# Scores of a windowed attention from packed stacks of 96 rows, with the keys' transfers issued by ScalarE

## The chip, the cores and the metric

The kernel runs on one core of a Trainium2 chip. The metric is device time in microseconds (us) of one execution, smaller is better. The core has five engines with queues of their own: TensorE (PE, matmuls), VectorE (DVE), ScalarE (ACT), GpSimd (POOL) and SyncE (SP, which here issues transfers). SP, ACT and POOL can each start DMA transfers. Engines wait for each other and for transfers by semaphores.

## The reference

The input x is 8 batches of 750 rows of 256 values. Three stages follow, each added to its input (the first replaces it):

```python
h = tok(x)                               # 32-tap causal filter, then two 256x256 products and biases: 8 x 751 x 256
h = h + attn(layernorm(h))               # 16 heads of 16, each row sees the last 64 rows
h = h + ffn(layernorm(h))                # 8 experts, the best 2 of each row, silu(g) * u, weighted by their probability

# attn:
scores  = einsum('bhsd,bhtd->bhst', q, k) * SCALE + window_mask     # (j <= i) & (j > i - 64)
weights = softmax(scores, axis=-1)
out     = einsum('bhst,bhtd->bhsd', weights, v)
```

All inputs and the output are float32. The attention's scores are the part that this case is about.

## The kernel before

Rows are padded to 768 per batch: 6 tiles of 128, 12 blocks of 64. A Python loop writes out nine turns (`turn(t)`, t = 0 to 8) for each engine; turn t works on the attention of batch t (its head) and on the end of batch t - 1 (its tail: output projection, second norm, router, scatter of the rows to the experts' slots in DRAM). Turn 0 has a head only, turn 8 a tail only. After the turns a second function, `experts`, takes 104 tiles of 128 rows through the experts; the change does not touch it.

**Precision.** Scores are computed with the fast float32 form of the matmul (fp32r), whose operands lose low bits. So queries and keys are split into a high and a low part (`q_split`; `k_high`, `k_low`), and a score is the sum of three products: high by high, high by low, low by high.

**A turn on PE.** The filter and its product (L989 to L1013), the tail's transposes and projection (L979, L1013), then the projections of queries, keys (L943, into `dve_bank`) and values (L943, into `act_bank`). Queries come as four chunks g: eight heads by half a batch, 384 rows, six blocks. ACT copies each result out as the high part (L607, L611), and DVE subtracts it from the result to get the low part (L788, L794). Keys go straight to `k_high` and `k_low`, 128 partitions of 8 heads by 16 values. Queries take one more step: SP copies them, head by head (L366, eight transfers per chunk), into `q_blocks`, where each head's 16 partitions have columns of their own and all else is zero, so that one matmul over 128 partitions gives the scores of eight heads at once. `q_blocks` has three slots for the four chunks, so the fourth waits until the first chunk's scores are done.

**Maxima.** For each of 24 blocks a "fill" computes rough scores (high by high alone): a mask matmul (L1025, 512 columns of bf16) and four matmuls of 128 columns (L1028), one for each pair of heads. DVE takes the maximum of each row (L809). After six fills DVE splits the maxima in two bf16 parts (L710 to L713), PE transposes them (L1038), ACT copies them (L592), and SP moves them (L374) into two rows of `qmask_and_max`, 6 KB each. Twelve fills run before the score loop ("early fills"), the other twelve inside it, at the units that the table `FILL_AT` names; `MAXIMA_AT` names the units after which the transposes of the third and fourth chunk stand.

**The score loop.** For each unit m of 24 (one block of 64 queries by eight heads, 128 keys): a mask matmul of 66 rows that also subtracts the maxima (L1047), three matmuls of 128 rows by 512 columns (L1051, L1052, L1053), an exponential on ACT (L587), and two units later eight small matmuls with the values (L1068). PE waits before the first unit of a chunk for that chunk's maxima (`max_placed`). DVE copies out results (L820) and works on the tail's routing in between; the order on each engine is the order in which the code stands.

**Queues.** SP's queue in a turn: the save of the tail's rows (L356), queries 0 and 1, the shifted copy of the values (L382, L383, after ACT's value copies), queries 2, maxima 0 and 1, queries 3, maxima 2 and 3. At the end SP loads the experts' first weights (L404), after the last unit and the last scatter, since their buffers overlap the attention's. POOL writes masks at the start (L443 to L497), computes powers for both norms (L503, L512), loads x, and scatters rows (L533). DVE ends a turn by waiting for the scatter of that turn.

```python
sp.wait_ge(probs_used, probs_before(B))
sp.wait_ge(scattered[1], (B - 1) * N_SCATTER)
sp.dma_start(shared["w_in"], w_in_t.rearrange("(c p) e n -> p c e n", p=P)).then_inc(w_in_loaded, 16)
```

## Time and profile before

| what | value |
|---|---|
| median of three runs | 1209.83 us (1207.06 to 1212.68) |
| the profiled execution | 1217.81 us |
| its span, first to last instruction | 1216.1 us |
| mean granted clock of PE | 0.92 |
| busy share of PE, DVE, ACT, POOL | 87%, 52%, 30%, 27% |
| DMA moved in all | 93.57 MB |

Durations are read from the profiled execution. A matmul's length in the timeline holds its pipeline, so the pace of PE is read from one start to the next. The granted clock is the share of full speed that PE was allowed: 1.00 is the upper of its two levels (2.4 GHz), 0.50 the lower (1.2 GHz), and a value between says how the stretch was shared.

### The profile page before, as it was taken

The numbers are of one execution on the slowest core, as the hardware profiler recorded it, in microseconds if no ns is written. First come the engines' busy times: TensorE is split into PE (matmuls) and PEld (weight loads), VectorE is DVE, ScalarE is ACT, GpSimd is POOL, SyncE is SP. The second block draws the span as 40 slices with busy tenths as digits, with TensorE's granted clock in tenths as the row PEclk, the third lists the DMA queues.
The fourth block names the chain that finished last, engine by engine and source line by source line (L and its number), as shares of the span: only waits on it lengthen the run. The fifth ranks groups of instructions, "written<-read, shape, count | busy, mean of one in ns | idle before, by whom it ended". The sixth has DMA issues, their size and how long they took to land. (4 is left out here: it accounts for less than half of the span.)

```text
span 1216.1 us, 23977 instructions
## 1 busy us (share of the span) xinstructions
PE 1052.4 (87%) x8061; PEld 808.9 (67%) x8125; DVE 630.9 (52%) x1655; ACT 360.6 (30%) x733; POOL 328.9 (27%) x287
## 2 busy tenths in 40 slices
PE   4688999999899899899899989985089999999990
PEld 3366776776677677678677667754067777887870
DVE  3743545365265355454536436533656666676650
ACT  4122223223232222222222323222133443443430
POOL 3400100400310310230040031031434555555541
PEclk9689989999899998998999999896589999999995
DMA  2220130140141132123114013119435566666547
GB/s 89 47 47 12 54 64 15 56 114 16 54 104 27 50 81 50 33 82 62 20 61 105 16 54 83 24 47 375 129 66 92 91 95 95 95 96 95 90 71 220
DMA packets 107058, 93.57 MB, mean 77 GB/s; under 512 B 63160, under 2 KB 100160, under 8 KB 106072
## 3 DMA queue, kind: packets, MB, share of 16 engines
q1 hardware_dynamic: 83600, 53.00, 18.1%
q0 software_dynamic: 22016, 37.85, 15.8%
q10 hardware_dynamic: 1360, 1.58, 0.4%
q8 instruction: 57, 0.93, 0.4%
q14 instruction: 25, 0.20, 0.1%
HBM read 37.28 MB, written 42.15 MB: 65 GB/s over the span
## 5 line engine op out<-in xcount | busy, mean ns | idle before, releaser
L533 POOL DMA_INDIRECT x_slots<-xn,slot_now x96 | 96.2, 1002 | 405.0 <-DVE slot_now L764 374.1
L1285 POOL DMA_INDIRECT sums<-y,rows x104 | 161.8, 1556 | 146.0 <-DVE y L1346 111.9
L587 ACT ACTIVATE probs<-act_bank 128x512 f32<-128x512 f32 x192 | 114.7, 597 | 270.6 <-PE act_bank L1053 270.6
L809 DVE TENSOR_REDUCE neg_max<-dve_bank 128x4 f32<-128x512 f32 x192 | 126.4, 689 | 131.9 <-PE dve_bank L1028 131.0
L1028 PE MATMUL dve_bank<-k_high,q_blocks 128*128 128x128 f32 x768 | 137.5, 315 | 0.0
L1051 PE MATMUL act_bank<-q_blocks,k_high 128*128 128x512 f32 x192 | 124.7, 649 | 0.0
L1028 PEld LDWEIGHTS dve_bank<-k_high,q_blocks 128*128 128x128 f32 x768 | 120.3, 199 | 5.6
L1409 PE MATMUL y_bank<-x_h_xn,prod_t 128*128 x416 | 107.9, 383 | 0.0
L1047 PE MATMUL act_bank<-qmask_and_max,query_mask 66*128 66x512 bf16 x192 | 81.9, 427 | 26.5 <-DMA qmask_and_max<-max_t 26.4
L1402 PE MATMUL in_bank<-w_in_high,rows_high 128*128 x208 | 92.6, 445 | 3.7 <-issue 3.4
L820 DVE COPY out_t<-out_bank 128x256 f32<-128x256 f32 x96 | 40.6, 423 | 103.9 <-PE out_bank L1068 103.9
L943 PE MATMUL dve_bank<-xnt,wqkv_sb 128*128 128x384 f32 (+2 forms) x256 | 87.6, 502 | 6.1 <-ACT xnt L581 6.1
L1326 DVE TENSOR_TENSOR hid<-in_bank,biases 128x512 f32<-128x512 f32 x104 | 71.9, 692 | 38.7 <-PE in_bank L1402 38.5
L1402 PE MATMUL in_bank<-w_in_high,rows_low 128*128 x208 | 83.6, 402 | 0.0
L1402 PE MATMUL in_bank<-w_in_low,rows_high 128*128 x208 | 83.4, 401 | 0.0
L1053 PE MATMUL act_bank<-q_blocks,k_low 128*128 128x512 f32 x192 | 83.1, 433 | 0.0
L1052 PE MATMUL act_bank<-q_blocks,k_high 128*128 128x512 f32 x192 | 83.1, 433 | 0.0
L1346 DVE SCALAR_TENSOR_TENSOR y<-biases,rows,y_bank 128x256 f32<-128x256 f32 x104 | 50.0, 480 | 58.4 <-PE y_bank L1409 58.4
L1305 ACT COPY prod_t<-turn_bank 128x256 f32<-128x256 f32 x104 | 38.7, 373 | 138.4 <-PE turn_bank L1428 138.4
L943 PEld LDWEIGHTS dve_bank<-xnt,wqkv_sb 128*128 128x128 f32 x256 | 49.2, 195 | 43.4 <-issue 18.0
L1409 PEld LDWEIGHTS y_bank<-x_h_xn,prod_t 128*128 128x128 f32 x416 | 71.8, 193 | 5.6
L1386 PE MATMUL row_bank<-ident,rows 128*128 128x128 f32 x208 | 40.9, 279 | 34.4 <-DMA rows<-x_slots 34.1
(189 smaller groups left out, 1739.4 us busy)
## 6 DMA issues: line engine op xcount, KB each, us to landing
rows<-x_slots SPq DMA_DIRECT2D x104, 129.0 KB, 2.5
q_blocks<-q_split SPq DMA_DIRECT2D x256, 48.0 KB, 2.4
sums<-h_kept SPq DMA_DIRECT2D x8, 768.0 KB, 3.7
out<-sums SPq DMA_DIRECT2D x8, 736.0 KB
x_h_xn<-in_x POOLq DMA_DIRECT2D x8, 640.0 KB, 5.0
w_in_staged<-in_w_in_t SPq DMA_DIRECT2D x1, 4096.0 KB, 21.5
v_b<-v_a SPq DMA_DIRECT2D x8, 408.0 KB, 3.9
v_b<-v_a SPq DMA_DIRECT2D x8, 340.0 KB, 5.2
```

Source lines behind the costliest of these rows:

```text
L533: pool.indirect_dma_start(out=x_slots, out_offset=bass.IndirectOffsetOnAxis(ap=slot_now[:, k, i:i + 1], axis=0), in_=xn2[:, i, :], in_offs ...
L587: act.activation(probs[:, m % 3, :, :], bank.rearrange("p (h q) -> p h q", h=HC), ACT.Exp).then_inc(act_copied, 1)
L809: dve.tensor_reduce(neg_max[:, g, j * PAIRS:(j + 1) * PAIRS], bank.rearrange("p (a k) -> p a k", a=PAIRS), AX.X, ALU.max, negate=True).the ...
L943: last = pe.matmul(out, stationary(c), moving(c), start=(c == 0), stop=(c == DC - 1))
L1028: last = pe.matmul(bk[:, pair * P:(pair + 1) * P], q_blocks[:, g % SLOTS, 0, j, 2 * pair:2 * pair + 2, :].rearrange("p a q -> p (a q)"), k ...
L1047: pe.matmul(bk, query_mask[:, min(n, 1), :], qmask_and_max[:, g % 2, j * HC * W:(j + 1) * HC * W], start=True, stop=False)
L1051: pe.matmul(bk, k_high[:, c, keys], queries[0], start=False, stop=False)
L1052: pe.matmul(bk, k_high[:, c, keys], queries[1], start=False, stop=False)
L1053: pe.matmul(bk, k_low[:, c, keys], queries[0], start=False, stop=True).then_inc(act_filled, 1)
L1285: pool.indirect_dma_start(out=sums, out_offset=bass.IndirectOffsetOnAxis(ap=rows[:, k, D + 1:D + 2].bitcast(mybir.dt.uint32), axis=0), in_ ...
L1402: last = pe.matmul(in_bank[:, k % 2, :], r[:, k % 2, c, :], w[:, c, bass.ds(e, 1), :], start=(n == 0), stop=(n == len(parts) - 1))
L1409: last = pe.matmul(y_bank[:, k % 2, 0:D], prod_t[:, k % 2, c, :], w_out_sb[:, c, bass.ds(e, 1), :], start=(c == 0), stop=(c == DC - 1))
```

## The change

Each pair of heads gets a stack of its own. `q_stack` has, for every chunk, block and pair, 96 rows: 48 for each head of the pair, which are its 16 values three times (high, high, low); `k_stack` has the same 96 rows for the keys (low, high, high), 32 partitions of `k_split` spread over 96. One matmul over 96 rows now sums all three products. A 97th row holds ones on the key side and the negative maxima on the query side, so the maxima come in with the same matmul. A score unit becomes a mask matmul (L1028 of the changed kernel) and four matmuls of 97 rows by 128 columns (L1031); fills use the same stacks (L1011), 96 rows. What else moves:

- ACT writes two copies of the high part (keys L593, queries L598), DVE the low part; keys are projected before queries.
- The keys now need transfers: per turn eight, one for each pair and half of the heads, from ACT's own queue, behind the query copies and ahead of the value copies.
- Queries take 48 rows per head and not 16; there is a place for all four chunks, so no chunk waits for a slot.
- Maxima stay float32: no split on DVE, one transfer per chunk and not two, which SP writes to the 97th row.
- The late fills stand at units 0 to 11 and the transposes of the third and fourth maxima at units 7 and 13.
- The mask tile `qmask_and_max` and its set-up on POOL go; ACT and DVE zero the stacks and set the row of ones in turn 0.
- Buffers overlap otherwise: the experts' first weights wait only for the transfers of keys and queries of the last turn. DVE waits for the scatter before the second norm of the next turn, not at a turn's end.

```diff
-FILL_AT = {1: 12, 2: 13, 3: 14, 4: 15, 5: 16, 6: 17, 11: 18, 12: 19, 13: 20, 14: 21, 15: 22, 16: 23}
-MAXIMA_AT = {8: 2, 17: 3}
+FILL_AT = {m: EARLY_FILLS + m for m in range(2 * STEPS)}
+MAXIMA_AT = {7: 2, 13: 3}
...
                 def place_queries(g):
                     sp.wait_ge(dve_copied, dve_has(t, "query", g))
                     for a in range(HC):
-                        sp.dma_start(q_blocks[a * HD:(a + 1) * HD, g % SLOTS, :, :, a, :].rearrange(
-                                         "p l j q -> p (l j) q").bitcast(F32),
...
+                        row = PACK // 2 * (a % 2)
+                        sp.dma_start(q_stack[row:row + PACK // 2, g, :, a // 2, a % 2, :].bitcast(F32),
+                                     q_split[a * HD:(a + 1) * HD, g, :, :].bitcast(F32)).then_inc(q_placed[g], 16)
...
-            sp.wait_ge(probs_used, probs_before(B))
-            sp.wait_ge(scattered[1], (B - 1) * N_SCATTER)
+            for c in range(DC):
+                sp.wait_ge(k_placed[c], B * N_KEYS)
+            for g in range(CHUNKS):
+                sp.wait_ge(q_placed[g], B * N_PLACE)
...
-                pool.memset(qmask_and_max[0:W, :, :], 1.0).then_inc(pool_chain, 1)
...
+                def place_keys(c):
+                    act.wait_ge(dve_copied, dve_has(t, "key", 2 * c + 1))
+                    for pair in range(PAIRS):
+                        act.dma_start(k_stack[0:PACK, c, pair, W:KP].bitcast(F32),
+                                     k_split[2 * HD * pair:2 * HD * (pair + 1), c, :, :].bitcast(F32)
+                                     ).then_inc(k_placed[c], 16)
...
                     if j == 0:
+                        pe.wait_ge(k_placed[c], (t + 1) * N_KEYS)
                         pe.wait_ge(q_placed[g], (t + 1) * N_PLACE)
...
-                    pe.matmul(bk, k_high[:, c, keys], queries[0], start=False, stop=False)
-                    pe.matmul(bk, k_high[:, c, keys], queries[1], start=False, stop=False)
-                    pe.matmul(bk, k_low[:, c, keys], queries[0], start=False, stop=True).then_inc(act_filled, 1)
+                    for pair in range(PAIRS):
+                        last = pe.matmul(bk[:, pair * P:(pair + 1) * P], k_stack[0:PACK + 1, c, pair, n * W:n * W + P],
+                                         q_stack[0:PACK + 1, g, j, pair, :, :].rearrange("p a q -> p (a q)"),
+                                         start=False, stop=(pair == PAIRS - 1), skip_group_check=True)
+                    last.then_inc(act_filled, 1)
```

PE around unit 17 before (out<-in by the program's names; in brackets what an instruction waits for):

```order
L1047 MATMUL act_bank<-qmask_and_max,query_mask 128x512 [waits act_copied]
L1051 MATMUL act_bank<-q_blocks,k_high 128x512
L1052 MATMUL act_bank<-q_blocks,k_high 128x512
L1053 MATMUL act_bank<-q_blocks,k_low 128x512
L1068 MATMUL out_bank<-probs,v_a 17x64 [waits act_copied]
L1068 MATMUL out_bank<-probs,v_a 17x64 x7
L1038 MATMUL act_bank<-ident_b,max_parts 48x128 [waits parts_ready,act_copied]
L1047 MATMUL act_bank<-qmask_and_max,query_mask 128x512 [waits act_copied,max_placed_3]
```

and in the changed kernel, from the transpose behind unit 13 on (a unit is now an L1028 and four L1031, the last fill stands at unit 11):

```order
L1020 MATMUL act_bank<-ident,neg_max 24x128 [waits act_copied,dve_copied]
L1028 MATMUL act_bank<-query_pick,query_mask 128x512 [waits act_copied]
L1031 MATMUL act_bank<-q_stack,k_stack 128x128 x4
L1049 MATMUL out_bank<-probs,v_b 17x64 [waits out_copied,act_copied]
L1049 MATMUL out_bank<-probs,v_b 17x64 x7
L1060 MATMUL dve_bank<-ident,out_t 128x128 [waits dve_copied,out_copied]
L1060 MATMUL dve_bank<-ident,out_t 128x128 x3
```

The transpose of the fourth maxima stood right ahead of unit 18, which waits for them (`max_placed_3`); now units 14 to 17 stand between, and a unit has four narrow matmuls where it had three wide ones.

ACT in a steady turn before, from the query copies to the transposes' copies:

```order
L607 ACTIVATE q_split<-dve_bank 128x384 [waits dve_filled] x4
L611 CAST k_high<-dve_bank 128x512 [waits dve_filled] x2
L611 CAST k_high<-dve_bank 128x2x256 [waits dve_filled]
L614 COPY v_a<-act_bank 128x32x16 [waits act_filled] x3
L581 COPY st<-act_bank 128x512 [waits act_filled] x2
```

and in the changed kernel:

```order
L593 CAST k_split<-dve_bank 128x2x384 [waits dve_filled] x4
L598 ACTIVATE q_split<-dve_bank 128x768 [waits dve_filled] x4
L575 DMA k_stack<-k_split 96x1x768 [waits dve_copied,probs_used]
L575 DMA k_stack<-k_split 96x1x768 x3
L575 DMA k_stack<-k_split 96x1x768 [waits dve_copied]
L575 DMA k_stack<-k_split 96x1x768 x3
L608 COPY v_a<-act_bank 128x32x16 [waits act_filled] x3
L559 COPY st<-act_bank 128x512 [waits act_filled] x2
```

Keys and queries have changed places, and eight issues stand between the query copies and the value copies.

SP in a steady turn of the changed kernel (before, two chunks, the shift, a third chunk and four transfers of maxima came in this order, and the fourth chunk behind them):

```order
L359 DMA q_stack<-q_split 48x6x64 [waits dve_copied,probs_used]
L359 DMA q_stack<-q_split 48x6x64 x7
L359 DMA q_stack<-q_split 48x6x64 [waits dve_copied]
L359 DMA q_stack<-q_split 48x6x64 x7
L371 DMA v_b<-v_a 64x1632 [waits act_copied]
L372 DMA v_b<-v_a 64x1360
L359 DMA q_stack<-q_split 48x6x64 [waits dve_copied]
L359 DMA q_stack<-q_split 48x6x64 x7
L364 DMA q_stack<-max_t 1x24x128 [waits act_copied]
L359 DMA q_stack<-q_split 48x6x64 [waits dve_copied]
L359 DMA q_stack<-q_split 48x6x64 x7
L364 DMA q_stack<-max_t 1x24x128 [waits act_copied] x3
```

The fourth chunk has moved between the first maxima and the other three.

## Rows read from the trace of the kernel before

**Rows 1.** the page, parts 1 and 5: busy times; maxima on DVE.

```profile
PE 1052.4 (87%) x8061; PEld 808.9 (67%) x8125; DVE 630.9 (52%) x1655; ACT 360.6 (30%) x733; POOL 328.9 (27%) x287
...
L809 DVE TENSOR_REDUCE neg_max<-dve_bank 128x4 f32<-128x512 f32 x192 | 126.4, 689 | 131.9 <-PE dve_bank L1028 131.0
```

**Rows 2.** timeline of PE (start us, length us, [idle before]), t = 4.

```profile
440.89 10.59 PE L943 MATMUL dve_bank<-xnt,wqkv_sb 128*128 128x384 f32 x32 [0.78 <-ACT xnt L581]
...
457.86 0.74 PE L1028 MATMUL dve_bank<-k_high,q_blocks 128*128 128x128 f32 x4
...
470.00 0.59 PE L1047 MATMUL act_bank<-qmask_and_max,query_mask 66*128 66x512 bf16 x1
```

**Rows 3.** the same view: two fills, one bare score unit.

```profile
458.45 0.39 PE L1025 MATMUL dve_bank<-key_mask,query_pick 128*128 128x512 bf16 x1
...
459.07 0.39 PE L1025 MATMUL dve_bank<-key_mask,query_pick 128*128 128x512 bf16 x1
...
512.75 0.39 PE L1047 MATMUL act_bank<-qmask_and_max,query_mask 66*128 66x512 bf16 x1
...
513.77 0.42 PE L1068 MATMUL out_bank<-probs,v_b 128*17 128x64 f32 x16
514.12 0.39 PE L1047 MATMUL act_bank<-qmask_and_max,query_mask 66*128 66x512 bf16 x1
```

**Rows 4.** the same view: a transpose of maxima, units 18 and 19.

```profile
505.26 0.23 PE L1038 MATMUL act_bank<-ident_b,max_parts 128*48 128x128 bf16 x1
508.53 0.39 PE L1047 MATMUL act_bank<-qmask_and_max,query_mask 66*128 66x512 bf16 x1 [3.04 <-DMA qmask_and_max<-max_t]
...
510.67 0.61 PE L1047 MATMUL act_bank<-qmask_and_max,query_mask 66*128 66x512 bf16 x1
```

**Rows 5.** windows of t = 4 (last: clock, DMA share, GB/s): the loop.

```profile
470.00:505.30 35.30, 35.30 (x409) 24.85 (x415) 17.78 (x64) 10.86 (x20) 0.00 (x0) 0.93 0.08 13
508.60:522.00 13.40, 12.23 (x167) 7.85 (x168) 3.13 (x9) 3.58 (x6) 8.51 (x10) 0.87 0.26 91
```

**Rows 6.** timeline of POOL: the next turn's first step.

```profile
534.28 1.37 POOL L503 TENSOR_TENSOR rstd<-var_eps,half_neg 128x6 f32<-128x6 f32 x1 [9.48 <-DVE var_eps L700]
```

**Rows 7.** timelines of DVE and POOL: the norm at t = 0 and 4.

```profile
28.72 14.91 DVE L706 TENSOR_SCALAR x_h_xn<-x_h_xn,moments,rstd 128x256 f32<-128x256 f32 x6 [1.49 <-POOL rstd L503]
...
35.91 6.19 POOL L471 TENSOR_SCALAR_AFFINE_SELECT qmask_and_max<-qmask_and_max 64x3072 bf16<-64x3072 bf16 x2
...
436.88 2.28 DVE L706 TENSOR_SCALAR x_h_xn<-x_h_xn,moments,rstd 128x256 f32<-128x256 f32 x6 [1.49 <-POOL rstd L503]
```

**Rows 8.** timelines of PE, ACT, DVE: the passage to the experts.

```profile
837.30 5.29 PE L943 MATMUL out_bank<-rt_sb,st 128*128 128x8 f32 x24 [0.68 <-ACT st L581]
...
845.11 2.94 ACT L568 CAST w_in_high<-w_in_staged 128x1024 fp32r<-128x1024 f32 x3 [7.86 <-DMA w_in_staged<-in_w_in_t]
...
849.60 0.20 DVE L717 COPY logits<-out_bank 128x48 f32<-128x48 f32 x1
```

**Rows 9.** DMA issues: out<-in, queue, count, KB each, us to landing.

```profile
q_blocks<-q_split SPq DMA_DIRECT2D x256, 48.0 KB, 2.4
...
v_b<-v_a SPq DMA_DIRECT2D x8, 408.0 KB, 3.9
v_b<-v_a SPq DMA_DIRECT2D x8, 340.0 KB, 5.2
```

**Rows 10.** timelines of ACT and SP, t = 4: query copies and transfers.

```profile
446.35 0.49 ACT L607 ACTIVATE q_split<-dve_bank 128x384 fp32r<-128x384 f32 x1 [0.80 <-PE dve_bank L943]
...
444.41 10.78 SPq L366 DMA_DIRECT2D q_blocks<-q_split  x16
```

**Rows 11.** windows: queries alone; shift and queries; weights from DRAM.

```profile
449.00:455.00 6.00, 6.00 (x28) 4.96 (x27) 3.78 (x9) 1.79 (x4) 0.00 (x0) 1.00 0.44 73
458.50:462.50 4.00, 4.00 (x34) 3.82 (x33) 3.82 (x7) 0.25 (x1) 0.00 (x0) 1.00 0.93 208
823.00:846.00 23.00, 13.19 (x59) 11.45 (x57) 7.38 (x26) 2.65 (x4) 1.75 (x2) 0.72 0.99 401
```

More of the change, by code:

```diff
@@ L62 @@
 DVE_ORDER = ([("h", k) for k in range(3)] + [("proj", k) for k in range(3)]
-             + [("query", g) for g in range(CHUNKS)] + [("key", k) for k in range(3)]
+             + [("key", k) for k in range(CHUNKS)] + [("query", g) for g in range(CHUNKS)]
              + [("max", f) for f in range(EARLY_FILLS)])
@@ L638, in turn @@
                     act.wait_ge(q_placed[g], (t + 1) * N_PLACE)
-                    act.wait_ge(max_placed[g], (t + 1) * N_MAX)
+                    act.wait_ge(max_placed[g], (t + 1) * 16)
+                for c in range(DC):
+                    act.wait_ge(k_placed[c], (t + 1) * N_KEYS)
                 act.wait_ge(v_shifted, (t + 1) * 32)
@@ L784, in turn @@
                 if has_head:
+                    for k in range(CHUNKS):
+                        c, half = divmod(k, 2)
+                        cols = slice(half * HALF, (half + 1) * HALF)
+                        bank = fill("key", k)
+                        dve.wait_ge(k_rounded, t * CHUNKS + k + 1)
+                        dve.tensor_tensor(k_split[:, c, 0, cols], bank[:, 0:HALF], k_split[:, c, 1, cols],
+                                          ALU.subtract).then_inc(dve_copied, 1)
                     for g in range(CHUNKS):
@@ L787, in turn @@
                         dve.wait_ge(q_rounded, t * CHUNKS + g + 1)
-                        dve.scalar_tensor_tensor(q_split[:, g, 1, :], bank[:, 0:HALF], SCALE, q_split[:, g, 0, :],
+                        dve.scalar_tensor_tensor(q_split[:, g, 2, :], bank[:, 0:HALF], SCALE, q_split[:, g, 0, :],
                                                  ALU.mult, ALU.subtract).then_inc(dve_copied, 1)
-                    for k in range(3):
-                        bank = fill("key", k)
-                        dve.wait_ge(k_rounded, t * 3 + k + 1)
-                        d, s = thirds(k_low, bank, W)[k]
-                        dve.tensor_tensor(d, s, thirds(k_high, bank, W)[k][0], ALU.subtract).then_inc(dve_copied, 1)
                 if has_tail:
+                    for k in range(K):
+                        dve.wait_ge(scattered[k], (t - 1) * N_SCATTER)
                     norm_rows(h2, xn2_cols, 1, t - 1)
@@ L954, in project_keys @@
                 def project_keys():
-                    def weight(c, m):
-                        return wqkv_sb[:, c, D + m * P:D + (m + 1) * P]
-                    for k in range(3):
-                        bk = dve_open("key", k)
-                        if k < 2:
-                            last = product(bk[:, 0:512], lambda c: weight(c, k), lambda c: xnt[:, c, 0:512])
-                        else:
-                            for m in range(2):
-                                last = product(bk[:, m * 256:(m + 1) * 256], lambda c: weight(c, m),
-                                               lambda c: xnt[:, c, 512:SP_])
+                    for k in range(CHUNKS):
+                        m, half = divmod(k, 2)
+                        last = product(dve_open("key", k)[:, 0:HALF], lambda c: wqkv_sb[:, c, D + m * P:D + (m + 1) * P],
+                                       lambda c: xnt[:, c, half * HALF:(half + 1) * HALF])
                         last.then_inc(dve_filled, 1)
@@ L1044, in scores @@
                     if j == 0:
-                        pe.wait_ge(max_placed[g], (t + 1) * N_MAX)
+                        pe.wait_ge(max_placed[g], (t + 1) * 16)
                     bk = act_open("scores", m)
-                    pe.matmul(bk, query_mask[:, min(n, 1), :], qmask_and_max[:, g % 2, j * HC * W:(j + 1) * HC * W],
-                              start=True, stop=False)
-                    keys = slice(n * W, n * W + P)
-                    queries = [q_blocks[:, g % SLOTS, part, j, :, :].rearrange("p a q -> p (a q)") for part in range(2)]
-                    pe.matmul(bk, k_high[:, c, keys], queries[0], start=False, stop=False)
-                    pe.matmul(bk, k_high[:, c, keys], queries[1], start=False, stop=False)
-                    pe.matmul(bk, k_low[:, c, keys], queries[0], start=False, stop=True).then_inc(act_filled, 1)
+                    pe.matmul(bk, query_mask[:, min(n, 1), :], query_pick[:, :, :].rearrange("p a q -> p (a q)"),
+                              start=True, stop=False, skip_group_check=True)
+                    for pair in range(PAIRS):
[3 more added lines that the diff above has]
+                    last.then_inc(act_filled, 1)
                 def values(m):
```

213 lines of the change are left out of this document (98 added, 115 removed).

## The prediction

> **What bounds the kernel now.** The busy line of the page comes first [rows 1]: PE is busy 87% of the span, every other engine half of it or less. The reader is to see from it that work taken off PE is worth its own length, as long as no new wait takes its place. Next the order of time on PE in one steady turn (the fifth, t = 4). It has a front, in which queries, keys and values are projected, and a loop of 24 score units. In the front PE runs from 440.89 without a gap to the twelve early fills of the maxima (L1025 and L1028), which start at 457.86; the loop starts at 470.00 [rows 2]. In the loop a score unit (one L1047, then L1051 to L1053) takes 512.75 to 513.77, 1.02 us, and the values another 0.35, together 1.37 us; a fill of the maxima, one mask matmul and four of 128 columns, takes 458.45 to 459.07, 0.62 us [rows 3]. In the same view stands the one long gap of the loop: before unit 18 PE waits 3.04 us for a transfer of maxima, and the two units behind it take 2.14 and 2.08 us, not 1.37 [rows 4]; the windows give a granted clock of 0.87 from there to the turn's end and 0.93 before it, where the first units are slow too, so part of either stretch runs at the lower of the two levels [rows 5]. Last, the beginning of the program (t = 0) and the passage from the last turn to the experts, where PE waits for others.
>
> **The change part by part.** The sum is against the profiled execution, 1217.81 us (span 1216.1); the three timed runs have a median of 1209.83, 8 us less, and I take the same difference off both.
>
> *Score units.* L1051 to L1053 and L1047 become one mask matmul and four matmuls with 97 rows, 128 weights and 128 columns: the shape of a fill but for the row count. The trace has no matmul of 97 rows. L1047 has 66 and the fills have 128; I take the fill's 0.62 us. So 1.02 − 0.62 = 0.40 us, 24 units × 8 turns = 192 times: 76.8 us. The bounds are 0.62 (the fill) and 1.02 (no gain, if four weight loads filled the unit). Will DVE or ACT be late instead? DVE is busy 17.8 and ACT 10.9 of the 35.3 us from unit 0 to unit 17 [rows 5]; the change brings all twelve late fills into units 0 to 11, and such a unit still takes PE 0.62 + 0.35 + 0.62 = 1.59 us against 0.69 us for a maximum on DVE [rows 1], and a bare unit 0.97. Neither engine decides.
>
> *The wait at unit 18.* The last maxima are now transposed at unit 13, not 17, so four units of 0.97 us, an out-transpose and the ranks lie between them and unit 18; the old way took 508.53 − 505.26 = 3.27 us. The wait (8 × 3.04) and the slow units behind it (8 × (2.14 + 2.08 − 2 × 1.37) = 8 × 1.48) go: 36.1 us. POOL is next in line: its scatters end at 534.28 − 9.48 = 524.8, and it then idles until the next turn needs it [rows 6]. From unit 16 on the turn gets some 7.7 us shorter, so it still fits, by under 2 us.
>
> *The beginning.* POOL's set-up of the removed mask tile (a memset and two selects, the latter alone 6.19 us) lies beside DVE's norm of the first batch, which takes 14.91 us there and 2.28 in a steady turn [rows 7]. Gone: 12.6 us at most, 0 at least if something else slows it; POOL keeps a few short set-ups, so 10.5.
>
> *The passage to the experts.* SP issues the load of the experts' weights (L404) only after the last turn, and ACT waits for it until 845.11; DVE splits three weights before it comes to the logits at 849.60, which PE had ready at 842.6 [rows 8]. In the new order SP issues the load after the last maxima, some 10 us before the turn's end. That brings 849.6 − 842.8 = 6.8, and a little over 1 us since POOL's scatters no longer share the engines with it: 8 (bounds 0 and 10).
>
> *What is added in the front.* Before, keys reached PE by copies alone; now 8 transfers of 288 KB (96 rows of 3 KB) per turn do it, and the 32 of the queries grow from 48 to 72 KB in the same 256 B pieces (the sizes of before are in [rows 9]). ACT copies twice the columns: 384 cost 0.49 us [rows 10], so 768 at most 0.98; PE takes 10.59 / 8 = 1.3 us to fill a bank [rows 2], which hides it. In ACT's queue the eight key issues (SP's queries take 10.78 / 16 = 0.67 us each [rows 10]) stand ahead of the value copies; behind those wait PE's transposes for the router, 1 us late, and SP's shift of the values. The order in a turn: keys first, so the first queries are ready at about 440.9 + 5 × 1.3 + 1.5 = 448.9, 4.5 us later than SP starts them now; ACT issues keys from 452.4. Before unit 0, SP's queue must move three chunks of queries (1.77 MB), the shift (0.77 MB) and the first maxima, ACT's the keys (2.36 MB). How fast? The row that is nearest is 458.5 to 462.5, where the shift and queries share the engines: 208 GB/s at a share of 0.93, so 224 when full; the slow bound is queries alone, 73 GB/s, the fast one the load from DRAM, 401 [rows 11]. Up to 452.4 queries move 72 KB per issue, 0.37 MB. The other 4.53 MB at 224 GB/s take 20.2 us, to 472.6; issue, landing and use of the maxima take 3 more: unit 0 starts at 475.5, not 470.0. With this wait PE falls to its lower clock in the early fills and the routing: 1 us more. So 6.5 us in each of seven turns, and 4 in the first turn, where PE already waits for maxima: 49.5 us. The bounds per turn are 1 (everything lands in time) and 21.6 (keys at 73 GB/s: 32.3 us from 452.4, then 6.9 for six fills and the routing).
>
> The Trainium skill, "DMA: Bandwidth & Descriptors", section "Issuing engines are not separate DMA queues", speaks against the part of the change that gives the keys to ScalarE: transfers started by different engines run on the same 16 DMA engines and interleave, so a second issuer saves issue time alone. The share of 0.93 with one issuer agrees as far as it goes; no row shows two. By that rule the keys add to the queries, as summed here; without it the front would lose about 1 us and the time would be that of the first rival.
>
> Together: 76.8 + 36.1 + 10.5 + 8 − 49.5 = 81.9 us, 1217.8 to 1136 in a profiled execution, 1128 as the runs go.
>
> **The rivals.** *All transfers hidden.* The front then loses 1 us per turn: 131.4 − 8 = 123 us, 1086. For it speaks that DMA is nearly idle in the rest of the turn and at 0.44 while queries go alone; against it that 4.9 MB have to land in some 21 us. *Keys behind queries.* If both queues share the engines evenly, the second half of the keys lands only at about 471, six fills and the routing follow, and unit 0 starts near 478 with the clock down for longer: 10.5 us per turn, 131.4 − 77.5 = 54, 1156; with less overlap up to 1190. Against it: long pieces should get the greater part of the bytes. *Slower.* One mechanism: the key transfers themselves, each reading only 32 partitions, run at the rate of the queries. Unit 0 then waits on them at every turn. The gain is used up at 131.4 / 8 = 16.4 us per turn, which means about 87 GB/s for the keys; at 73 GB/s the time is 1209.8 − 131.4 + 7 × 21.6 + 15 = about 1245. For it speaks the row of 73 GB/s, against it that queries are there held by their issue (0.65 us each at a share of 0.44). *The unit is no shorter*, because four weight loads fill it: then 36.1 + 18.5 − 49.5 = 5, 1205. The fills' own 0.62 us, with the same four loads, speak against that.
>
> **How the numbers follow.** The forecast, 1128, has 0.55 for 1105 to 1150; hidden transfers 0.17; keys behind queries 0.19; no shorter unit 0.03; slower 0.06. The range 1088 to 1175 takes in nearly all of the first rival, more than half of the second, and leaves out the rest, some 0.18. What a measurement can tell from no change is 0.5%, 6 us either side. Faster by more than that: 0.91; within it 0.03; slower 0.06.
>
> **What would show it.** In the profile after: units of about 0.62 us between two value groups; no DMA wait before unit 18; DVE's first norm under 5 us; the logits of the last turn no longer behind the split. In the front a wait of PE for the keys or queries before the seventh early fill, or for the first maxima before unit 0, at a DMA share near 1 from 452 to 472; some 6 us between where unit 0 starts now and then, counted from the first projection (29.1 us now). The forecast is wrong if a unit takes over 0.75 us, if that start moves by less than 2 or more than 10 us, or if ACT stands in its issues so long that PE waits for the value copies.

## The result and the profile after

The changed kernel takes 1345.74 us (median of 4 runs, 1332.84 to 1355.72), the kernel before, in runs beside it, 1211.26 (1207.06 to 1213.37): a ratio of 1.108, 95% interval 1.0969 to 1.119. (Ratios and their intervals leave out executions over 1.5% above the fastest of their kernel; medians take all.) Forecast were 1128 us, so the sign was wrong. The profiled execution took 1352.44 us with a span of 1350.7; its mean granted clock was 0.773, against 0.920 before.

The busy line of the page answers to [rows 1]. PE has the same share, 87%, but of a longer span: the change took matmul columns away and PE is busy 116 us longer.

```profile
PE 1168.6 (87%) x8221; PEld 971.1 (72%) x8317; DVE 612.4 (45%) x1565; ACT 384.5 (28%) x741; POOL 318.6 (24%) x282
```

The timeline of PE in the same turn (t = 4) answers to [rows 2]. The columns are start, length, engine, line, operation, and in brackets the idle time before it with what ended it.

```profile
498.14 10.59 PE L931 MATMUL dve_bank<-xnt,wqkv_sb 128*128 128x384 f32 x32 [0.78 <-ACT xnt L559]
508.57 5.34 PE L931 MATMUL act_bank<-wqkv_sb,xnt 128*128 128x256 f32 x24
521.33 2.82 PE L960 MATMUL act_bank<-ident,xn 128*128 128x128 f32 x12 [7.42 <-ACT v_a L608]
524.01 1.31 PE L1011 MATMUL dve_bank<-k_stack,q_stack 96*128 96x128 f32 x4
525.12 0.65 PE L1007 MATMUL dve_bank<-key_mask,query_pick 128*128 128x512 bf16 x1
...
543.62 0.59 PE L1028 MATMUL act_bank<-query_pick,query_mask 128*128 128x512 bf16 x1
```

Unit 0 starts 45.5 us after the first projection, not 29.1, and the rows name a new wait: 7.42 us for the value copies. ACT's timeline shows what holds them: eight issues of key transfers take 11.82 us, 1.48 each, and the copies stand behind them, in the place where [rows 10] show ACT free.

```profile
508.77 0.81 ACT L598 ACTIVATE q_split<-dve_bank 128x768 fp32r<-128x768 f32 x1 [0.48 <-PE dve_bank L931]
508.83 11.82 ACTq L575 DMA_DIRECT2D k_stack<-k_split  x8
520.69 1.57 ACT L608 COPY v_a<-act_bank 128x512 f32<-128x512 f32 x3 [11.11 <-issue]
```

The windows answer to [rows 5]: start and end, length, busy time of PE, PEld, DVE, ACT and POOL with the count of instructions, and last the granted clock, the DMA share and GB/s. The reader is to see the clock: 1.00 in the projections, 0.70 in the gap, 0.50 in the early fills and in the loop up to 582.6, although PE has no idle time there (39.00 of 39.00 us). Only the end of the loop runs at the upper level.

```profile
498.10:513.90 15.80, 15.76 (x56) 10.56 (x56) 9.16 (x28) 6.44 (x8) 2.80 (x2) 1.00 0.52 126
513.90:521.30 7.40, 0.01 (x1) 0.00 (x0) 0.00 (x0) 0.61 (x2) 0.00 (x0) 0.70 0.98 209
521.30:543.60 22.30, 22.27 (x96) 21.08 (x99) 8.30 (x12) 3.23 (x7) 0.00 (x0) 0.50 0.69 131
543.60:582.60 39.00, 39.00 (x305) 33.19 (x312) 14.62 (x50) 8.26 (x15) 0.00 (x0) 0.50 0.02 3
584.50:599.70 15.20, 14.08 (x271) 11.51 (x272) 5.86 (x19) 6.39 (x12) 5.98 (x6) 0.98 0.16 56
```

At that end a bare unit can be read at the upper clock, as in [rows 3]: mask at 589.93, values at 590.64, the next mask at 591.00. A unit is 0.71 us, and 1.07 with the values (before: 1.02 and 1.37).

```profile
589.93 0.39 PE L1028 MATMUL act_bank<-query_pick,query_mask 128*128 128x512 bf16 x1
...
590.64 0.42 PE L1049 MATMUL out_bank<-probs,v_b 128*17 128x64 f32 x16
591.00 0.39 PE L1028 MATMUL act_bank<-query_pick,query_mask 128*128 128x512 bf16 x1
```

Turns 3 to 7 look like t = 4 in the front (45.1 to 45.5 us up to unit 0). In t = 1 and 2 the clock comes back behind the router's transposes, the early fills run at 1.00, and unit 0 starts 38.9 and 38.2 us after the first projection; behind the routing the clock falls again. So every loop, also that of turn 0, starts at 0.50. Here t = 1, from the early fills on; its loop stays low up to its last microseconds and takes 64.3 us.

```profile
175.60:185.60 10.00, 9.16 (x77) 8.80 (x76) 7.67 (x14) 0.58 (x3) 0.00 (x0) 1.00 0.81 152
185.80:247.10 61.30, 60.67 (x534) 50.53 (x545) 18.99 (x64) 14.25 (x25) 6.34 (x8) 0.50 0.11 25
```

The turn t = 4 in parts, from such starts (us; the two experiments further on stand beside it):

| | filter to first projection | first projection to unit 0 | unit 0 to next filter | turn |
|---|---|---|---|---|
| before | 18.1 | 29.1 | 51.6 | 98.8 |
| after | 18.1 | 45.5 | 56.1 | 119.6 |
| e5_wide_burst | 18.1 | 50.5 | 37.6 | 106.1 |
| e14_both14 | 18.1 | 36.8 | 37.5 | 92.4 |

Two smaller places. DVE's first norm of [rows 7] fell from 14.91 to 2.87 us. In the passage to the experts ([rows 8]) the logits no longer stand behind the split, but the last norm waits for the scatters, so that the logits come 31.5 us after the last output transpose (957.66), as before (31.7).

```profile
28.31 2.87 DVE L700 TENSOR_SCALAR x_h_xn<-x_h_xn,moments,rstd 128x256 f32<-128x256 f32 x6 [1.49 <-POOL rstd L479]
...
979.50 2.03 DVE L700 TENSOR_SCALAR xn<-h_kept,moments,rstd 128x256 f32<-128x256 f32 x6 [9.28 <-DMA x_slots<-xn,slot_now]
989.13 0.21 DVE L705 COPY logits<-out_bank 128x48 f32<-128x48 f32 x1 [0.91 <-PE out_bank L931]
```

### The profile page after: what moved, and what is told of

It is laid out like the page before. It is cut to its first block and busy times, and to the rows that moved or that the text cites. A ratio compares the mean times of both kernels' runs of the same rounds, so it can differ in the third digit from the quotient of the medians.

```text
span 1350.7 us, 24284 instructions
## 1 busy us (share of the span) xinstructions
PE 1168.6 (87%) x8221; PEld 971.1 (72%) x8317; DVE 612.4 (45%) x1565; ACT 384.5 (28%) x741; POOL 318.6 (24%) x282
## 5 line engine op out<-in xcount | busy, mean ns | idle before, releaser
L801 DVE TENSOR_REDUCE neg_max<-dve_bank 128x4 f32<-128x512 f32 x192 | 131.7, 692 | 276.2 <-PE dve_bank L1011 276.2
L1011 PE MATMUL dve_bank<-k_stack,q_stack 96*128 96x128 f32 x768 | 229.9, 459 | 6.0 <-DMA q_stack<-q_split 6.0
L1031 PE MATMUL act_bank<-q_stack,k_stack 97*128 97x128 f32 x768 | 211.2, 415 | 0.0
L1011 PEld LDWEIGHTS dve_bank<-k_stack,q_stack 96*128 96x128 f32 x768 | 198.9, 317 | 16.7
L1031 PEld LDWEIGHTS act_bank<-q_stack,k_stack 97*128 97x128 f32 x768 | 177.4, 283 | 14.9
L1028 PE MATMUL act_bank<-query_pick,query_mask 128*128 128x512 bf16 x160 | 91.2, 570 | 3.5 <-DMA q_stack<-max_t 3.5
L931 PE MATMUL dve_bank<-xnt,wqkv_sb 128*128 128x384 f32 x256 | 87.5, 501 | 6.1 <-ACT xnt L559 6.1
L931 PEld LDWEIGHTS dve_bank<-xnt,wqkv_sb 128*128 128x128 f32 x256 | 49.3, 195 | 41.5 <-ACT xnt L559 8.2
L960 PE MATMUL act_bank<-ident,xn 128*128 128x128 f32 x96 | 22.8, 427 | 64.5 <-ACT v_a L608 50.9
L1007 PE MATMUL dve_bank<-key_mask,query_pick 128*128 128x512 bf16 x129 | 77.0, 597 | 0.7 <-issue 0.7
```

Of the source, the lines that this page charges most:

```text
L801: dve.tensor_reduce(neg_max[:, g, j * PAIRS:(j + 1) * PAIRS], bank.rearrange("p (a k) -> p a k", a=PAIRS), AX.X, ALU.max, negate=True).the ...
L931: last = pe.matmul(out, stationary(c), moving(c), start=(c == 0), stop=(c == DC - 1))
L1007: pe.matmul(bk, query_pick[:, 0:2, :].rearrange("p a q -> p (a q)"), key_mask[:, min(n, 1), :, :].rearrange("p a k -> p (a k)"), start=Tru ...
L1011: last = pe.matmul(bk[:, pair * P:(pair + 1) * P], q_stack[0:PACK, g, j, pair, :, :].rearrange("p a q -> p (a q)"), k_stack[0:PACK, c, pai ...
L1028: pe.matmul(bk, query_mask[:, min(n, 1), :], query_pick[:, :, :].rearrange("p a q -> p (a q)"), start=True, stop=False, skip_group_check=True)
L1031: last = pe.matmul(bk[:, pair * P:(pair + 1) * P], k_stack[0:PACK + 1, c, pair, n * W:n * W + P], q_stack[0:PACK + 1, g, j, pair, :, :].re ...
```

## The experiments

Each ratio is against the kernel before, run beside it. In the diffs WIDE stands for one matmul of the key mask, `pe.matmul(bk, query_pick[:, 0:2], key_mask[:, 0], start=True, stop=True)`, 512 columns, into the bank of the next late fill, which that fill overwrites.

The first four ask what the gap, the issuer and the bytes are worth (theory A: the gap is the cause).

**e1_keys_by_sp.**

```diff
-                    place_keys(0)            # ScalarE, ahead of the value copies
-                    place_keys(1)
+                place_keys(0)                # SyncE
                 place_queries(0)
+                place_keys(1)
                 place_queries(1)
```

> The changed kernel, but SyncE issues the eight key transfers of a turn (keys of chunk parity 0, queries 0, keys of parity 1, queries 1), so that ScalarE's value copies stand behind no issue. Theory A (ScalarE's issues make PE wait 7.4 us, this drops the granted clock to 0.50, and the mix of fills, values and narrow units does not bring it back until the late fills end): PE's wait at the router's transposes goes, but a wait of some 5 us for transfers comes at the seventh early fill; where that is short the clock stays at 1.00; 1230 to 1300 us. Rival B (the narrow units cannot hold the clock, gap or no gap): clock 0.50 in the loop of every turn, 1320 to 1350. Rival C (the bytes are the loss): unit 0 starts as late as in the changed kernel, 41 to 45 us after the first projection, 1320 to 1350.

1350.55 us, 1.114 (1.109 to 1.119). The value copies are in time and unit 0 starts 40.3 us after the first projection, 5 earlier, but a wait of 6.83 us for queries stands at the seventh early fill, and the loop is at 0.50. A's range is missed; the time lies at the upper end of the one that B and C share.

```profile
513.34 0.58 PE L1004 MATMUL dve_bank<-key_mask,query_pick 128*128 128x512 bf16 x1 [6.83 <-issue]
```

**e2_keys_once.**

```diff
-                    place_keys(0)
-                    place_keys(1)
+                    if not has_tail:
+                        place_keys(0)
+                        place_keys(1)
```

> The changed kernel with the key transfers made in the first turn alone; the later turns score against the keys of the first batch, so this part of the computation is left out. No issue on ScalarE and half the bytes in seven turns. Theory A: no gap, the clock stays at 1.00, a turn takes 88 to 92 us, 1080 to 1130 us. Rival B: the loop runs at 0.50 all the same, some 20 us more per turn, 1210 to 1290. Rival C: as A, 1080 to 1130 (this run does not tell A from C).

1276.24 us, 1.0505 (1.0436 to 1.0574): B's range. No key transfer, no gap, twelve fills at the upper clock; then 1.99 us of waiting for the first maxima, behind the routing, and the next 39 us at 0.50 with PE busy throughout. The bytes and the gap are worth some 70 us; the loop's loss remains without them. Whether the wait or the routing ahead of it drops the clock here, the run does not tell.

```profile
490.43 0.61 PE L1029 MATMUL act_bank<-query_pick,query_mask 128*128 128x512 bf16 x1 [1.99 <-DMA q_stack<-max_t]
```

```profile
469.00:488.00 19.00, 18.50 (x125) 16.54 (x125) 11.35 (x21) 5.63 (x11) 1.46 (x1) 1.00 0.73 128
490.40:529.40 39.00, 38.97 (x304) 33.18 (x311) 14.00 (x47) 8.02 (x14) 0.00 (x0) 0.50 0.11 17
```

**e3_warm_gap.**

```diff
                         project_values(i)
+                    for _ in range(34): WIDE
```

> The changed kernel with 34 mask matmuls of 512 columns (bf16, 0.22 us each at the upper clock, 7.3 us together) on PE between the value projections and the router's transposes, where PE waits for ScalarE. Key transfers and issues are left as they are. Theory A: the clock stays at 1.00 through the wait, fills take 0.62 us, and the loop 37 to 42 us in place of 56; a turn shrinks by 15 to 25 us, 1160 to 1230 us in all, unless a wait for transfers drops the clock afterwards. Rival B: the clock falls in the loop all the same, over 1310. Rival C: no change, 1330 to 1350, since the transfers end when they did.

1330.33 us, 1.0924 (1.085 to 1.0999): in B's range and at the edge of C's, with A's exception in the rows. The clock is held through the gap, falls behind a later wait of 2.56 us for queries (t = 4; in four other turns only in the routing), and stays down in the loop.

```profile
511.90:519.30 7.40, 7.29 (x33) 3.14 (x32) 0.00 (x0) 0.58 (x2) 0.00 (x0) 1.00 0.92 216
519.40:527.30 7.90, 5.35 (x41) 4.92 (x43) 3.83 (x6) 2.35 (x5) 0.00 (x0) 1.00 0.86 186
538.90:570.00 31.10, 31.10 (x246) 26.43 (x251) 12.13 (x45) 6.85 (x13) 0.00 (x0) 0.50 0.02 4
```

**e4_before_gap.**

```diff
+                    for n in range(4):       # ScalarE, kernel before, ahead of the value copies
+                        act.copy(probs[...], zero[...])
```

> The kernel before, with four copies of 1536 columns on ScalarE (some 1.7 us each, 7 us together) ahead of the value copies of each turn, so that PE has the same gap ahead of the router's transposes, with wide units and no further transfer. Theory A: the clock drops to 0.50 in the gap, the early fills and the routing run slow (7 to 10 us more), and the wide units bring it back within a few units; 14 to 22 us per turn, 1320 to 1390 us. If a gap costs only its own length: 5 to 7 us per turn, 1250 to 1270. If the clock stays low through the whole loop with wide units too: over 30 us per turn, 1450 or more.

1239.07 us, 1.0224 (1.0174 to 1.0273): under all three ranges, since the copies took 5.99 us and PE waited only 2.00; so it says nothing of a gap of 7. But its rows, and those of before read again, show the point that all of this hangs on: both fall to 0.50 in the routing or right behind it in each of the steady turns that I read (five of before, four of e4), and are back at 1.00 within 8 us, in units with 512-column products. Here the kernel before, t = 4, routing, units 0 to 2, and the rest up to unit 18:

```profile
463.50:470.00 6.50, 6.11 (x42) 5.74 (x42) 3.73 (x9) 0.52 (x2) 0.00 (x0) 0.84 0.25 41
470.00:474.60 4.60, 4.60 (x14) 3.10 (x14) 0.62 (x3) 1.44 (x3) 0.00 (x0) 0.50 0.01 1
474.60:505.30 30.70, 30.70 (x396) 21.75 (x402) 17.16 (x61) 9.42 (x17) 0.00 (x0) 1.00 0.09 15
```

So theory A fell, and D took its place: waits and the routing drop the clock in both kernels; the old units bring it back, the packed ones do not, though they run on at the upper clock once it is there.

**e5_wide_burst.**

```diff
+                for _ in range(16): WIDE     # between the routing and unit 0
                 for m in range(SCORES + 2):
```

> The changed kernel with 16 mask matmuls of 512 columns (bf16) on PE between the routing and unit 0; nothing else. New theory D (waits and the routing's 8-column matmuls drop the clock in both kernels; before, the 512-column units bring it back within 5 us, the narrow units with their fills do not, but they hold it once it is up): 16 matmuls cost 5 to 7 us per turn, the clock is back at 1.00 by unit 0 and stays, the loop takes 37 to 42 us in place of 56; 8 to 13 us less per turn, 1240 to 1285 us. Rival B (narrow units can neither restore nor hold it): the clock falls again behind the burst, the loop still takes 50 to 56 us, 1370 to 1400. Rival E (the clock needs the front's waits to be gone): as B.

1234.66 us, 1.0178 (1.013 to 1.0226): D, a little below its range. Gap, transfers and issues are those of the changed kernel (the front is at 0.50), and 111 us are gone:

```profile
459.80:482.00 22.20, 22.20 (x96) 21.00 (x99) 8.29 (x12) 3.18 (x7) 0.00 (x0) 0.50 0.71 135
482.00:487.40 5.40, 5.40 (x17) 2.12 (x18) 0.62 (x3) 0.24 (x1) 0.00 (x0) 0.63 0.00 1
487.50:524.90 37.40, 36.28 (x592) 31.03 (x601) 20.15 (x68) 14.80 (x26) 5.97 (x6) 1.00 0.07 24
```

**e6_sparse_fills.**

```diff
-FILL_AT = {m: EARLY_FILLS + m for m in range(2 * STEPS)}
-MAXIMA_AT = {7: 2, 13: 3}
+FILL_AT = {1: 12, ..., 6: 17, 11: 18, ..., 16: 23}
+MAXIMA_AT = {8: 2, 17: 3}
```

> The changed kernel with the tables of the kernel before for the late fills and the maxima (fills at units 1 to 6 and 11 to 16, maxima at 8 and 17). Theory D, if it is the fills between the units that keep the clock down: it comes back in the bare units 7 to 10, and holds or falls again at 11; the loop gets 6 to 14 us shorter, less 3 us for the wait at unit 18 that comes back: 1270 to 1330 us. If the narrow units themselves keep it down while fills have no part in it, the clock stays at 0.50 to the end: 1360 to 1400. If the end of the low stretch in the changed kernel is a matter of time passed since the gap: no change of where it ends, 1350 to 1370.

1373.75 us, 1.1356 (1.1274 to 1.1438): not the fills. The bare units stay at 0.50 (first row), and the clock comes back amid fills, 2.5 us after the third set of output transposes (that set ended at 468.91, the rise is at 471.4).

```profile
446.30:454.80 8.50, 8.50 (x89) 6.80 (x90) 3.42 (x22) 2.64 (x5) 0.00 (x0) 0.50 0.02 3
454.80:470.60 15.80, 15.80 (x133) 13.28 (x134) 5.66 (x12) 2.87 (x5) 0.00 (x0) 0.50 0.01 1
471.60:477.00 5.40, 3.34 (x62) 2.72 (x61) 2.65 (x9) 1.41 (x3) 0.93 (x1) 1.00 0.01 2
```

**e7_sp_burst** (e1 and e5 together).

> Keys issued by SyncE as in e1_keys_by_sp, and the burst of 16 mask matmuls ahead of unit 0. Theory D: as e5_wide_burst but with the front of e1: 1235 to 1290 us. Rival B: 1370 to 1400.

1223.46 us, 1.0093 (1.0057 to 1.0129): below the range given; D.

**e8_wide_units.**

```diff
-                    pe.matmul(bk, query_mask[...], query_pick[...], start=True, stop=False)
+                    for _ in range(3 if m < 6 else 1):
+                        pe.matmul(bk, query_mask[...], query_pick[...], start=True, stop=False)
```

> The changed kernel with each of the units 0 to 5 opened by three mask matmuls of 512 columns instead of one (twelve more per turn, 0.22 us each at the upper clock). Theory D: units of four 512-column sweeps, as wide as before, bring the clock back within 5 units, and the narrow ones hold it after that; the loop takes 40 to 45 us, 1245 to 1300. Rival B: the clock falls again from unit 6 on: 1320 to 1370. If width has no part in it, the clock stays at 0.50 and each of the 12 costs 0.43: 1345 + 8 * 5 = 1385.

1263.84 us, 1.037 (1.0305 to 1.0435): D. With two mask matmuls more in a unit the low stretch of the loop lasts 15 us, not 39, and the packed units behind run at 1.00.

```profile
493.20:507.50 14.30, 14.30 (x79) 10.76 (x82) 2.50 (x4) 2.39 (x4) 0.00 (x0) 0.50 0.28 43
510.40:540.00 29.60, 28.80 (x496) 24.08 (x503) 16.70 (x63) 11.82 (x21) 5.96 (x6) 1.00 0.08 26
```

**e9_reorder** to **e11_both** look for a faster version, on e1.

```diff
                 for f in range(EARLY_FILLS):
+                    if f == STEPS:
+                        ...                  # routing and first maxima's transpose moved here
+                        for _ in range(18): WIDE   # e10, e11; none in e9
                     block_scores(f)
+                for _ in range(12): WIDE     # e9: 12, e10: 0, e11: 8, e14: 14
...
+                    act.dma_start(q_stack[PACK:PACK + 1, ...], max_t[:, g, :])   # ScalarE, was SyncE
```

> Built on e7_sp_burst: the routing and the first maxima's transpose are moved ahead of the seventh early fill (they fill the wait for keys and queries there), ScalarE issues each transfer of maxima right behind its copy, so that it no longer stands behind eight query issues on SyncE, and the burst ahead of unit 0 has 12 mask matmuls. Theory D with the wait at the seventh fill still there: the clock falls in that wait, fills 6 to 11 run at 0.50, the burst brings it back; unit 0 starts 7 to 10 us earlier than in e7, 1145 to 1175 us. If it is the bytes that bound the front (rival C): unit 0 starts no more than 3 us earlier, 1200 to 1225.

1180.85 us, 0.9754 (0.9724 to 0.9784): faster than before, 6 above the range. In t = 4 unit 0 starts 42.1 us after the first projection, in e7 46.8: 5 earlier, not 7 to 10.

> As e9_reorder, but the wide matmuls (18) stand in the wait ahead of the seventh early fill instead of ahead of unit 0. Theory D: the clock does not fall in that wait, the fills behind it take 0.62 us, and with no later wait over 2 us it stays at 1.00 through the loop: 1120 to 1160 us. If any shorter wait ahead of unit 0 drops the clock, narrow units do not bring it back: 1250 to 1290. Which of the two it is tells whether holding or restoring the clock is what counts.

1253.0 us, 1.0312 (1.0257 to 1.0368): the second branch. The clock is held up to unit 0, falls in a wait of 2.29 us for queries behind it, and then the loop runs at 0.50. So it goes in t = 2 to 7, with waits of 1.62 to 2.39 us in that place. In t = 1 no such wait stands there, and the same loop runs at 1.00 and takes 37.6 us: one kernel shows both levels, and what differs on PE is the wait.

```profile
470.74 0.59 PE L999 MATMUL dve_bank<-key_mask,query_pick 128*128 128x512 bf16 x1 [2.29 <-issue]
```

The loops of t = 1 and t = 4:

```profile
161.70:199.20 37.50, 36.32 (x603) 31.07 (x602) 20.48 (x70) 15.18 (x28) 5.93 (x6) 1.00 0.17 39
470.80:510.70 39.90, 39.90 (x329) 33.67 (x329) 14.80 (x50) 8.02 (x14) 0.00 (x0) 0.50 0.09 15
```

> As e10_hold with 8 mask matmuls more ahead of unit 0. Theory D: the surest form; 1130 to 1165 us: below the kernel before. Rival C: 1200 to 1225.

1158.38 us, but 1139.88 to 1187.55 in four runs, too wide for an interval.

**e12_late_load** (e7 with the load of the experts' weights behind the last scatters again).

> e7_sp_burst with the load of the experts' weights issued as in the kernel before, behind the last turn and its second scatter. If the early load is what holds the last scatters back and so makes the last norm wait 9.28 us: that wait falls under 3 us, but ScalarE's split and the logits wait for the load again; from the last turn's end to the logits 28 to 31 us as in both kernels, total within 4 us of e7. If the early load was worth the 8 us of the prediction: 8 us slower than e7, 1231.

1230.71 us, 1.0158 (1.0132 to 1.0184), 7 more than e7. The last norm waits 1.94 us, not 8.94, but the logits come 39.0 us after the last output transpose (827.60), in e7 32.4 (825.45):

```profile
842.10 2.03 DVE L699 TENSOR_SCALAR xn<-h_kept,moments,rstd 128x256 f32<-128x256 f32 x6 [1.94 <-POOL rstd L499]
866.56 0.20 DVE L704 COPY logits<-out_bank 128x48 f32<-128x48 f32 x1
```

The next six ask which matmuls bring the clock back. All but e14 and e15 are the changed kernel with another burst in e5's place.

**e13_narrow_burst.**

```diff
+                    for pair in range(PAIRS):      # 16 times
+                        pe.matmul(bk[...], q_stack[0:PACK, 1, 0, pair], k_stack[0:PACK, 1, pair, W:W + P],
+                                  start=True, stop=True)
```

> The changed kernel with 64 matmuls of 128 columns and 96 rows (the products of a fill, their result never read) between the routing and unit 0: as many columns as the burst of e5_wide_burst, in narrow pieces. If width is what brings the clock back: it stays at 0.50, the 64 cost about 12 us per turn, 1420 to 1450 us. If any unbroken stretch of matmuls does it: as e5, 1235 to 1270.

1439.96 us, 1.1899 (1.1839 to 1.196): the clock does not come back, in the burst or in the loop (the 0.53 is the end of a stretch at 1.00 that began in the early fills). So the delay that a burst makes is not what brings the clock back in e5.

```profile
574.90:587.70 12.80, 12.80 (x65) 12.80 (x64) 0.62 (x3) 0.24 (x1) 0.00 (x0) 0.53 0.31 48
587.80:620.00 32.20, 32.20 (x256) 27.36 (x255) 11.51 (x42) 6.82 (x12) 0.00 (x0) 0.50 0.01 2
```

**e14_both14** (e11 with 14 WIDE ahead of unit 0).

> e11_both with 14 mask matmuls ahead of unit 0 in place of 8. If the spread of e11 is turns in which 8 were too few: every turn has its loop at 1.00, the spread goes below 10 us, 1140 to 1155. If it is something else (the transfers): the spread stays and the median rises by the 6 matmuls, 1158 + 8 * 1.3 = 1168.

1151.11 us (1149.13 to 1153.28), 0.9483 (0.9459 to 0.9507): the first branch, and the fastest version with a narrow spread. The loop of t = 4:

```profile
537.70:575.20 37.50, 36.38 (x603) 31.13 (x602) 20.15 (x68) 14.81 (x26) 5.98 (x6) 1.00 0.15 37
```

**e15_before_burst** (the kernel before with e5's burst).

> The kernel before with the 16 mask matmuls between its routing and unit 0. If its wide units bring the clock back by themselves, the burst saves at most the 3 slow units of some turns (2 us) and costs 3.5 to 5: 1215 to 1240 us. If the kernel before also loses whole stretches of the loop to the low clock: under 1200.

1238.54 us, 1.0197 (1.0171 to 1.0223): the kernel before needs no help; the burst only costs, some 3 us per turn. The loop of t = 4 gets 2.2 us shorter (487.31 to 536.77, 49.5 us, not 51.6), since its first units are no longer slow.

**e16_turn_burst.**

```diff
+                for n in range(40):
+                    pe.transpose(bk[:, n % 4 * P:(n % 4 + 1) * P], ident[:, :], ident[:, :])
```

> The changed kernel with forty transposes (128 rows, 128 columns, f32, of the identity; result never read) between the routing and unit 0, 0.27 us each at the lower clock. If only 512-column matmuls bring the clock back: it stays at 0.50 and the forty cost 9 to 11 us per turn, 1415 to 1440 us. If transposes do it, as their place just ahead of the rise in the low loops suggests: the clock is back by unit 0, the loop takes 37 to 38 us, 1345 - 8 * 18.6 + 8 * 8 = about 1260.

1218.59 us (10 runs), 1.0032 (1.0001 to 1.0064): the clock comes back behind 128-column matmuls too, so the width of e13's was not what they lacked. The time is 41 us under the forecast, which had taken every front at the lower clock: in six of the seven turns from t = 1 on the clock comes back behind the router's transposes, and unit 0 starts 41.5 to 45.0 us after the first projection; in the seventh (t = 3) it does not, and that takes 51.3. First row the burst, second the loop:

```profile
477.20:480.00 2.80, 2.80 (x18) 2.80 (x18) 0.62 (x3) 0.24 (x1) 0.00 (x0) 0.59 0.53 80
483.40:500.00 16.60, 16.60 (x234) 14.66 (x232) 10.95 (x42) 6.23 (x11) 0.00 (x0) 1.00 0.04 8
```

**e17_rows96_burst** (WIDE on `query_pick[0:96]` and `key_mask[0:96]`) and **e18_narrow128_burst** (each WIDE cut in four of 128 columns).

> e5_wide_burst with its 16 mask matmuls of 512 columns cut to the first 96 of 128 rows (their result is never read). If it is the number of rows that decides whether the clock comes back (96 rows do not, 128 do): the loop stays at 0.50 and the 16 cost 7 us: 1345 + 8 * 7 = 1400 us. If the 512 columns decide: as e5, 1235 to 1260.

1234.59 us, 1.0181 (1.0132 to 1.0231): comes back.

> e5_wide_burst with each mask matmul cut in four of 128 columns (bf16, 128 rows, 64 per turn). If the number of rows decides: the clock comes back as in e5 and e16, 1220 to 1275 us. If narrow matmuls of this kind do not do it (so that the f32 of e16's transposes did): 0.50 in the loop, 1400 to 1440.

1227.69 us, 1.0101 (1.0034 to 1.0168): comes back. So neither 96 rows nor 128 columns by itself is it. What also sets e13's products apart is their type (fp32r) and their weight loads: 190 ns at the least and 333 in the median, against 95 and 112 for e18's and 139 and 142 for e16's. Which of these it is, or the rows and columns together, stays open.

```profile
L1139 PEld LDWEIGHTS dve_bank<-k_stack,q_stack x512: 190/333/338, 72.3 to 972.7; 96*128 96x128 f32 x171
```

## Why the prediction was wrong

*The step that failed* is the clock's price in the paragraph on the front: "With this wait PE falls to its lower clock in the early fills and the routing: 1 us more". In the front of t = 4 it cost 9 us: twelve fills at 1.20 instead of 0.62 are 7.0, the router's transposes at 2.82 instead of 1.5 another 1.3, the routing some 0.7. That holds for t = 3 to 7; in t = 1 and 2, where the clock came back in the early fills, it cost some 3. And the sum had no term at all for the loop, where it cost most: 56.1 us, against 37.6 in e5, whose loop differs by nothing but the clock that it starts with; 18.5 per turn. With 1 us per front forecast, that is about 8 × 18.5 + 5 × 8 + 2 × 2 = 192 us, of a miss of 1352 − 1136 = 216. Most of the rest are the gap of 7.4 us, where 5.5 were forecast for late transfers (13 us over seven turns), and the 8 us of the passage. [rows 5] had the warning: 0.93 up to unit 18, with slow units at the start. I read it as a stretch that runs low, and did not ask which instructions stood between the fall and the rise. They were the 512-column products that the change removes. That putting 512-column matmuls back raises the clock is shown (e5, e8); which of their properties does it stays open (e13, e16 to e18).

*Score units.* 0.71 us at the upper clock, not 0.62: 0.31 × 192 = 59 us, not 76.8, which is 2.2 us less per loop. The slow units at the loop's start in before were not in the sum; where the clock is up they go too, and e15 prices them at 2.2 us per loop. So e5's loop of 37.6 us is 14.0 under 51.6, and the sum's two terms for the loop were (76.8 + 36.1) / 8 = 14.1: that they agree is luck, since one error makes up for the other.

*The wait at unit 18* is gone; PE's waits for maxima in the changed kernel are two, at unit 0, 3.5 us in all. POOL still idles 3.61 us ahead of its first step in the next turn ([rows 6]: 9.48), so it did not become the bound.

*The front's transfers.* 209 GB/s at a share of 0.98 stood for the 224 forecast; that part was near. The value copies "1 us late" were 7.4 late, because an issue took ACT 1.48 us, not SyncE's 0.67 of [rows 10]; that was named as a sign of a wrong forecast. But e1 takes this wait away, meets another in its place, and its time is that of the changed kernel within the spread of either. The Trainium skill, "DMA: Bandwidth & Descriptors", section "Issuing engines are not separate DMA queues", says that a second issuer saves issue time alone. The runs agree: where the clock is brought back in both, the kernel with one issuer (e7, 1223.46 us) is not slower than the one with two (e5, 1234.66).

*The beginning* gave 45.56 − 33.24 = 12.3 us up to the first projection, 10.5 forecast. *The passage* (whose first term is 7.0 by [rows 8], 849.60 − 837.30 − 5.29, not 6.8) gave nothing between the two kernels, but the early load is worth what was forecast: 7 us in e12 against 8. That the shorter end of the turn leaves the scatters that much later behind it, which I had weighed for the next turn's POOL step and not here, would explain it; no run shows it by itself.

*The rivals.* The slower one (keys at 73 GB/s) was on the right side by the wrong mechanism: from 511 to 521 us of the changed kernel's execution the keys (q10, ScalarE's queue) moved 1.74 MB, 174 GB/s, and e2 without them is still slower than before. *Keys behind queries* did not happen: beside the keys the queries (q1, SyncE's queue) moved 0.40 MB, so the keys got the greater part of the bytes, as the prediction had argued. The columns are packets, MB and share of the engines' time.

```profile
q10 hardware_dynamic: 658, 1.74, 74.4%
q1 hardware_dynamic: 1641, 0.40, 24.6%
```

## What to carry to other kernels

Before you replace wide matmuls, look in windows of the granted clock for where it falls and what brings it back in each turn; if it is the work you are removing, price the whole stretch behind it at 1.2 GHz. A packed kernel can be faster (e14 by 5%), if something that brings the clock back stands between the last wait and the packed loop, and if that wait is as short as it can be made. An engine that is to issue transfers should have nothing behind them that another engine waits for: 11 us here (e5 against e7).

## What the runs showed of the hardware that I had not expected

- PE without idle time stayed at 0.50 for 39 us (543.60 to 582.60), and the same instructions ran at 1.00 for 37 us behind 16 matmuls that compute nothing (e5). Which level a stretch runs at depended on what stood ahead of it.
- Short waits were followed by the fall, though not always: in e10 all six of 1.62 to 2.39 us behind unit 0, in e3 one of 2.56; of the seven of 1.99 and 2.00 us in e4 two (t = 2 and 6, where the transposes behind them took 2.8 us, not 1.6 as in t = 4). Around the routing it fell without a wait too: in before, t = 4, PE was busy 6.11 of 6.50 us there.
- The same instructions did not always meet the same level: behind a gap of 7.2 to 7.4 us the clock came back in the early fills of t = 1 and 2 of the changed kernel, and not in t = 3 to 7, with gaps of 7.0 to 7.4. Why is open.
- The rise at the end of the low loops came within 3 us of the end of a set of output transposes in the five that I read (after, e2, e6, e10, e13); e16 shows that transposes bring it back. That they are the cause at the loops' end was not tried by moving them.
- An issue of a 288 KB transfer on ScalarE took 1.48 us at a DMA share near 1, on SyncE in e1 3.73 / 4 = 0.93.
